# Turning the quantised queries of a cross-attention block with a DMA transpose

### Which function is being tuned?

```python
q = (x @ Wq + bq).reshape(1, B * N, H, hd)               # x is layer-normalised, H = 16, hd = 16
q = jnp.transpose(q * scale, (0, 2, 1, 3))
s = jnp.maximum(jnp.max(jnp.abs(q), axis=-1, keepdims=True) / 127.0, 1e-08)
q = jnp.clip(jnp.round(q / s), -127.0, 127.0) * s        # _fq_sym(q, axis=-1); k alike
attn = jnp.einsum('bhqd,bhkd->bhqk', q, k)
attn = _fq_unsigned(jax.nn.softmax(attn, axis=-1), axis=-1)
out = jnp.einsum('bhqk,bhkd->bhqd', attn, v)
x = x + out @ Wp + bp
x = x + experts(_layernorm(x))
```

### What does the change do?

The transposes on PE and the copy on ACT are taken out; SP issues one DMA transpose from `q_rep` to `qT` for each tile. On DVE the rounding moves from slot 3 to slot 2, behind the scaling. In the bank `front` the queries and the turned first norm now have a half each. The first tile's transpose is issued ahead of those of V.

```diff
-        qT_psum = signal("qT_psum")
-        qT_done = signal("qT_done")
+        qT_done = signal("qT_done", 16)
...
+            def turn_queries(t):
+                sp_after(q_rep_done, t)
+                sp_after(scores_done, shift(t, -2))
+                sp.dma_start_transpose(qT[:, parity(t), :, :], q_rep[:, :, :, :].rearrange("p h r d -> p (h r d)")) \
+                    .then_inc(qT_done.sem, 16)
...
+            sp.wait_ge(q_rep_set, 1)
+            turn_queries((None, 0))
+            for c in range(DC):
+                sp.wait_ge(v_int_ready, c + 1)
+                sp.dma_start_transpose(V[:, :, c * P:(c + 1) * P], v_i[:, c, :]).then_inc(V_ready, 16)
...
+                    if u == 3 and exists(ahead):
+                        turn_queries(ahead)
...
-            def queries_out(t):
-                after(act, scores_done, shift(t, -2))
-                from_psum(qT_psum, qT_done, t, qT[:, parity(t), :, :], front_b)
...
-                    if u == 4:
-                        if exists(ahead):
-                            queries_out(ahead)
...
             def query_rounded(t):
                 after(dve, q_chain, t, 4)
-                after(dve, qT_psum, shift(t, -1))
+                after(dve, qT_done, shift(t, -1))
...
                     if u == 2:
                         if exists(ahead):
                             query_scaled(ahead)
+                            query_rounded(ahead)
...
                     if u == 3:
-                        if exists(ahead):
-                            query_rounded(ahead)
...
             def queries(t, c):
                 if c == 0:
                     after(pe, lnT1_done, t)
+                    after(pe, q_chain, shift(t, -1))
                     add_bias(front[:, 0:D], 2)
...
-            def turn_queries(t):
-
-                if number(t) == 0:
-                    pe.wait_ge(q_rep_set, 1)
-                after(pe, q_rep_done, t)
-                for p in range(PAIRS):
-                    last = nc.tensor.transpose(front_b[:, p, :],
-                                               q_rep[:, 2 * p:2 * p + 2, :, :].rearrange("p h r d -> p (h r d)"),
-                                               ident_b[:, :])
-                last.then_inc(qT_psum.sem, 1)
...
             def turn_first_norm(t):
-                after(pe, qT_done, shift(t, -1))
-                turn_norm(t, front, ln1, ln1_done, lnT1_psum)
+                turn_norm(t, front[:, D:2 * D], ln1, ln1_done, lnT1_psum)
```

More of the change, by code:

```diff
@@ L403, in _ @@
             load(x_ln, x_ln_in, (None, 2))
-            for c in range(DC):
-                sp.wait_ge(v_int_ready, c + 1)
-                sp.dma_start_transpose(V[:, :, c * P:(c + 1) * P], v_i[:, c, :]).then_inc(V_ready, 16)
             def sp_after(what, tile, nth=None):
@@ L504, in chunks @@
             def chunks(bank):
-                return bank[:, 0:D].rearrange("p (c q) -> p c q", q=P)
+                return bank.rearrange("p (c q) -> p c q", q=P)
             def first_norm_out(t):
-                from_psum(lnT1_psum, lnT1_done, t, lnT1[:, :, :], chunks(front))
-            def queries_out(t):
-                after(act, scores_done, shift(t, -2))
-                from_psum(qT_psum, qT_done, t, qT[:, parity(t), :, :], front_b)
+                from_psum(lnT1_psum, lnT1_done, t, lnT1[:, :, :], chunks(front[:, D:2 * D]))
             def attention_out(t):
-                from_psum(attnT_psum, attnT_done, t, attnT[:, :, :], chunks(back))
+                from_psum(attnT_psum, attnT_done, t, attnT[:, :, :], chunks(back[:, 0:D]))
             def second_norm_out(t):
-                from_psum(lnT2_psum, lnT2_done, t, lnT2[:, :, :], chunks(back))
+                from_psum(lnT2_psum, lnT2_done, t, lnT2[:, :, :], chunks(back[:, 0:D]))
             def residual_out(t):
@@ L588, in _ @@
                     weights_abs(3)
-            queries_out((None, 0))
             for e in range(4, ABS_SPLIT):
@@ L1372, in _ @@
                     pe.wait_ge(idents_ready, 2)
-                    turn_norm((None, 0), front, ln1, ln1_done, lnT1_psum)
+                    turn_norm((None, 0), front[:, D:2 * D], ln1, ln1_done, lnT1_psum)
             for c in range(DC):
@@ L1391, in _ @@
                 last.then_inc(kT_psum, 1)
-            turn_queries((None, 0))
             for i in range(2):
@@ L1398, in _ @@
             score((None, 0), 1)
-            pe.wait_ge(qT_done.sem, 1)
-            turn_norm((None, 1), front, ln1, ln1_done, lnT1_psum)
+            turn_norm((None, 1), front[:, D:2 * D], ln1, ln1_done, lnT1_psum)
             FFN_PARTS = 4
@@ L1511, in tile_work @@
                     if u == 4:
-                        if exists(ahead):
-                            turn_queries(ahead)
                         if exists(ffn1):
```

### What does the profiler show before the change?

How to read it: one execution, slowest core, us unless ns; L and a number is a source line. 1 busy time by engine, 2 the same in 40 slices (tenths; PEclk the granted TensorE clock), 3 DMA queues, 4 the chain that set the end, 5 groups by cost and what they waited for, 6 DMA issues and landing times.

```text
span 375.9 us, 8981 instructions
## 1 busy us (share of the span) xinstructions
PE 318.6 (85%) x2482; PEld 178.8 (48%) x2482; DVE 316.6 (84%) x705; ACT 293.3 (78%) x710; POOL 168.5 (45%) x506
## 2 busy tenths in 40 slices
PE   0955699799999998989899999999998999995964
PEld 0642244354445454545445554555554545554632
DVE  4797988998978999999999899989999999984641
ACT  1399699989878888989888889897989899983220
POOL 6220448873433535354535353535354545342322
PEclk9975555659688999999999899989999999896998
DMA  7991667657776687887866757675777687863000
GB/s 244 340 352 31 111 130 114 135 114 121 138 109 120 124 138 145 146 140 154 142 133 128 150 119 149 132 152 114 143 150 148 136 134 127 165 129 70 23 21 28
DMA packets 155746, 50.72 MB, mean 135 GB/s; under 512 B 146429, under 2 KB 153085, under 8 KB 155710
## 3 DMA queue, kind: packets, MB, share of 16 engines
q1 hardware_dynamic: 152990, 43.22, 60.3%
q10 hardware_dynamic: 2720, 7.08, 5.2%
HBM read 12.33 MB, written 2.10 MB: 38 GB/s over the span
## 4 chain that ended last, share of the span: by engine, by line
PE 25%; ACT 20%; DVE 16%; issue 15%; DMA 9%; POOL 5%; SPq 5%; ACTq 2%; DVEq 1%; POOLq 0%
ACT probs L558 14%; DVE s_max L893 10%; DMA probsT<-probs 7%; PE scores L1339 6%; SPq L418 3%; PE heads_out L1357 3%; POOL nb L686 3%; PE ffn L1462 2%; PE back L1429 2%; ACT w_scratch L497 2%; PE ffn L1417 2%; PE front L1313 2%; DMA wkv_sb<-in_wkv 2%; POOL nb L690 2%; ACTq L488 2%
## 5 line engine op out<-in xcount | busy, mean ns | idle before, releaser
L558 ACT ACTIVATE probs<-scores,nb,q_scale 128x512 uint8<-128x512 f32 x256 | 196.9, 778 | 36.6 <-POOL nb L690 35.9
L893 DVE TENSOR_REDUCE s_max<-scores 128x2 f32<-128x1024 f32 x128 | 155.4, 1215 | 22.6 <-PE scores L1339 21.9
L1339 PE MATMUL scores<-kT,qT 48*128 48x512 bf16 x256 | 88.1, 433 | 21.1 <-ACT probs L558 16.3
L686 POOL TENSOR_TENSOR nb<-s_max,q_nscale 128x2 f32<-128x2 f32 x128 | 32.9, 257 | 144.6 <-DVE s_max L893 127.1
L1339 PEld LDWEIGHTS scores<-kT,qT 48*128 48x128 bf16 x256 | 21.0, 94 | 80.0 <-ACT probs L558 55.7
L1417 PE MATMUL ffn<-gu_w,am 128*128 128x512 bf16 x224 | 58.1, 383 | 0.0
L1357 PEld LDWEIGHTS heads_out<-V,probsT 128*128 128x128 f16 x1024 | 37.5, 98 | 35.4 <-issue 23.1
L558 ACT ACTIVATION_READ_ACCUMULATOR probs<-scores,nb,q_scale 128x1 f32 x256 | 51.3, 200 | 0.0
L1357 PE MATMUL heads_out<-V,probsT 128*128 128x16 f16 x1024 | 46.3, 172 | 5.0 <-DMA probsT<-probs 4.9
L1462 PE MATMUL ffn<-dn_w,hm 128*128 128x256 bf16 x256 | 40.3, 299 | 2.7 <-DVE hm L1137 2.7
L690 POOL TENSOR_TENSOR nb<-nb,ln_levels 128x2 f32<-128x2 f32 x128 | 36.2, 283 | 10.0
(11 more groups left out here) (164 smaller groups left out, 491.6 us busy)
## 6 DMA issues: line engine op xcount, KB each, us to landing
w_raw<-in_w_experts ACTq DMA_DIRECT2D x8, 768.0 KB, 10.4
x_ln<-in_x SPq DMA_DIRECT2D x16, 128.0 KB, 2.3
x_res<-in_x SPq DMA_DIRECT2D x16, 128.0 KB, 2.7
probsT<-probs SPq DMA_TRANSPOSE x128, 3.1
out_x<-y SPq DMA_DIRECT2D x16, 128.0 KB, 1.9
ctxT<-in_ctx_t ACTq DMA_DIRECT2D x1, 512.0 KB, 5.6
wkv_sb<-in_wkv SPq DMA_DIRECT2D x1, 512.0 KB, 7.1
bias_row<-in_biases SPq DMA_DIRECT2D x1, 260.0 KB
```

Source lines behind the costliest of these rows:

```text
L558: nc.scalar.activation(low[:, j, :, 0], scores[i][:, j, :], ACT.Exp, bias=nb[:, i, j:j + 1], scale=q_scale[:, parity(t), hd:hd + 1], accum ...
L686: nc.gpsimd.tensor_tensor(nb0[:, i, :], s_max[:, i, :], q_nscale[:, parity(t), 2 * pair:2 * pair + 2], ALU.mult) \
L893: nc.vector.tensor_reduce(s_max[:, pair % 2, :], scores[pair % 2][:, :, :], axis=AX.X, op=ALU.max) \
L1339: last = nc.tensor.matmul(scores[pair % 2][:, j, :], qT[r, parity(t), pair, :], kT[r, pair, :], start=True, stop=True)
```

### How fast was the old version?

| | |
|---|---|
| time, median of 3 runs | 378.49 us (376.79 to 380.61) |
| the profiled execution | 377.72 us, span 375.9 us |
| PE busy (matmuls) | 318.6 us, 85% |
| DVE busy | 316.6 us, 84% |
| ACT busy | 293.3 us, 78% |
| POOL busy | 168.5 us, 45% |
| mean granted clock of TensorE | 0.877 |
| chain that ended last | PE 25%, ACT 20%, DVE 16%, issue 15%, DMA 9% |
| queue q1 (loads, stores, transposes) | 60.3% of 16 DMA engines' span |

### What happened to the run time?

The edit cost 1.0% of the run time.

| | before | changed |
|---|---|---|
| time, median | 378.49 us (376.79 to 380.69, 7 runs) | 382.95 us (381.73 to 384.67, 7 runs) |
| ratio to before, 95% interval | | 1.0105 [1.0068, 1.0142] |
| the profiled execution | 377.72 us, span 375.9 us | 383.16 us, span 381.4 us |
| PE, DVE, ACT, POOL busy | 318.6, 316.6, 293.3, 168.5 us | 315.4, 317.8, 280.9, 169.6 us |
| mean granted clock of TensorE | 0.877 | 0.856 |

The change made the kernel 1.05% slower. ACT has 12.4 us less to do, and the span is 5.5 us longer.

The account below looks back on a forecast made before the run. The prediction took no engine alone to set the pace, but the round of scores, maximum, bias and exponentials with two score buffers. Sum: 378.5 - 3 (copy) - 1 (first tile) = 374.5 us, 368 to 381 us at 8 in 10.

Parts of the forecast that it names:

- The gain kept from the copy: Each tile: of the 1.02 us copy of qT on ACT, about 0.6 us delayed an exponential; 0.2 us a tile kept, 3 us.
- The moved rounding: On DVE, the rounding now stands ahead of the next maximum and can cost a little of it; no size given.
- The first tile: Start of the kernel: scores, released by the copy of qT at 32.13, would begin earlier; about 1 us less.
- The new transpose's own landing: DMA transpose of the queries: like one of the probabilities (3.1 us), hidden because qT is wanted some three slots later.
- The strongest way to the slower side: DMA queue: a ninth large transpose delays the probabilities', products with V wait some 0.5 us a tile more; 383 us.

### Why was the prediction wrong?

It said 374.5 us, a gain of 4 us; 382.95 us was measured, 1.05% slower than 378.49 us [0.68%, 1.42%]. The percentages below are to runs of the kernel before made beside each kernel. The main cause is that neither half of the change buys time in a tile, and each half costs some. With the copy on ACT and the waits on it taken out of the kernel before, and nothing else, it took 381.68 us, 0.95% more than before [0.60%, 1.29%]. With the copy's work put back into the changed kernel, so that the moved rounding, the DMA transpose and the missing PE transposes are left, it took 382.24 us, 0.89% more [0.55%, 1.24%]. The two add up to more than the whole; why was not tried.

- **The gain kept from the copy, 0.2 us a tile (3 us): the step that failed.** The reading behind it was right: the copy delayed one exponential by about 0.6 us, and the next one was bound by POOL's bias as well. But two score buffers make two rounds, one of the even pairs and one of the odd ones. The copy stood in the even round; the odd round, bound by DVE and POOL, kept its 4.34 us from the maximum of a tile's last pair to that of the second pair of the next tile, with and without the copy. At full clock a tile took 18.6 us with the copy and without it. The gain was 0.0 us, not 0.2.
- **What freeing ACT did instead was not in the prediction.** The even pairs came 0.37 us sooner and waited for the odd ones. PE, which before idled for 0.34 us between the last maximum of a tile and the first of the next, now idled for 0.37 to 0.43 us just after it, ahead of another 0.3 to 0.4 us of idle time. Behind that its clock fell from 2.4 to 1.2 GHz in 7 of 9 tiles of the changed kernel's trace instead of 2 of 9, and in 6 of 9 with only the copy out. A tile with a fall took about 1 us more (19.9 us at a mean clock of 0.91 for 18.9 us at 1.00). Every kernel without the copy had a median clock of 0.8545 to 0.868 over its runs (0.858 with only the copy out, 12 runs), every kernel with it, or with its work put back, 0.874 to 0.879 (0.878 for the kernel before, 23 runs). The lack of PE's transposes was not the cause: with the eight of them put back, unread, into the changed kernel 6 of 9 tiles had a fall (384.34 us). That the idle time causes the falls is read from its place in the traces. How much of the changed kernel's loss the falls make is not shown: with the copy's work put back into it, read and waited for by nobody, the clock came back to 0.877, with falls in 3 of 9 tiles, but the time only to 382.24 us. The Trainium skill, TensorE: Matmul & The Clock Gate, section "What's actually happening", says that the lower rate is the default of the gate and that activity of PE releases it; the trace agrees in that the falls were more where PE's idle times lie together.
- **The moved rounding "can cost a little".** It was right in sign and had no number. Moved alone in the kernel before, it made the kernel take 381.02 us, 0.56% more [0.20%, 0.92%]: the maximum behind it began 1.32 us after the scaling instead of 0.93 us, in the odd round, where nothing is to spare; 0.1 to 0.2 us of it were left at the end of a full-clock tile. In the changed kernel that stretch was 1.47 us, and a full-clock tile took 18.9 us for 18.6. The prediction's sum gave the rounding no term of its own.
- **The first tile, about 1 us.** Right in what released it and about right in size: its scores began at 31.38 us for 32.13, released by the copy of kT. The start varies from one execution to the next: the first maximum began at 32.1 to 33.1 us in the four traced kernels with the old start, and at 31.2 to 32.5 us in the six with the new one.
- **The new transpose's own landing is hidden behind the three slots until its result is read.** Right, it landed in 2.9 us, and no scores waited for it. The margin is under a slot: issued one slot later, with the rounding put back, the scores waited 16.3 us in all for it, and the kernel took 385.87 us. So the rounding's cost was the price of the DMA transpose's early issue.
- **The strongest way to the slower side: one more transpose on the queue makes the probabilities late.** The time it named, 383 us, came, but by luck and another road: in the changed kernel the products with V waited less for the probabilities (8.7 us in all) than before (13.2 us). Taking the DMA transposes and the waits on them out of the changed kernel gave 382.51 us, 1.28% above before [0.19%, 2.38%], no gain to be seen; a spare transpose in the kernel before gave 382.12 us, 1.13% more with an interval from -0.34% to 2.60%, and its one trace has falls in 5 of 9 tiles though the copy is there. So whether the DMA transpose alone brings falls, and its share in the 0.89%, are open.

### What carries over to other kernels?

With two buffers there are two rounds; ask of each what binds it. Time taken off an engine in the round that does not set the pace only lets one half of the work run ahead and wait. Before a delay is counted as a gain, follow the instruction after next of the same engine; if it begins at the same time, the gain is idle time there. And idle time moved on PE is not neutral: compare the granted clock tile by tile, count the tiles with a fall, and take the clock of several executions, before explaining a difference of 1% by busy times.

### What did the runs show of the hardware?

- TensorE's clock fell though PE was busy for 17.82 us of a tile of 19.90 us (the changed kernel, from 208.60). From the maximum of the first pair of a tile to that of the third PE had 0.80 us idle ahead of a fall without the copy, and 0.34 us in the kernel before in a tile that had none. The relation is not strict: in the changed kernel the tile from 228.5 us has no fall and nearly the idle times of its neighbours (0.43 and 0.35 us), and in the kernel before the tile from 207.10 fell with 0.42 us. The Trainium skill, TensorE: Matmul & The Clock Gate, section "A second HAM failure mode: psum-queue depth-cycling", tells of a kernel in which frequent short idle times of PE between groups of matmuls made its clock go back and forth; the trace agrees in that in six of the seven tiles with a fall in the changed kernel no single idle time of PE between the first maximum and the fall was over 0.45 us.
- A DMA transpose of 128 x 1024 two-byte values from one SBUF tile to another landed in a median of 2.9 us (2.7 to 4.6), and its issue occupied SP's queue for a median of 1.24 us (the changed kernel, 16 transposes).
- In the changed kernel the stretch on DVE from the scaling to the maximum was 1.46 to 1.47 us in all eight tiles of the loop. With the rounding moved alone it was 1.47 us in the first tile of each of the loop's two turns and 1.32 us in the other six; with the DMA transposes and the waits on them taken out of the changed kernel it was 1.32 us in all eight. A tile of the changed kernel:

```profile
239.60 0.41 DVE L879 TENSOR_TENSOR q_s<-front,q_inv 128x256 int16<-128x256 f32 x1
...
240.13 0.39 DVE L886 CAST q_rep<-q_s 128x768 bf16<-128x768 int16 x1
...
241.07 1.21 DVE L895 TENSOR_REDUCE s_max<-scores 128x2 f32<-128x1024 f32 x1
```

  In the tiles behind the loop it was 1.32 to 1.39 us in all three. Whether the wait on the transpose or the transpose itself makes the difference was not tried; that 1.47 us also came without any such transpose speaks against the transpose alone.
